# Preloaded weights and rings of eight and nine buffers in a mixture-of-experts stage, with six stores of sums ahead of the wait for scatters

**Profile.** How to read it: one execution, slowest core, us unless ns; L and a number is a source line. 1 busy time by engine, 2 the same in 40 slices (tenths; PEclk the granted TensorE clock), 3 DMA queues, 4 the chain that set the end, 5 groups by cost and what they waited for, 6 DMA issues and landing times. The chain is left out here.

```text
span 2242.6 us, 39355 instructions
## 1 busy us (share of the span) xinstructions
PE 2048.1 (91%) x12889; PEld 1530.6 (68%) x12889; DVE 1099.0 (49%) x4126; ACT 935.7 (42%) x2965; POOL 614.7 (27%) x553
## 2 busy tenths in 40 slices
PE   7999899785999899799989979879998899699999
PEld 4676577563666555466655568768886577599998
DVE  4776244475777632577754358721221565411221
ACT  3565122253777521377752135422222566333332
POOL 0677466421222100122210002222223122212212
PEclk9999899887999999999999979989999999799999
DMA  7600599875900110100000091111121910466662
GB/s 280 251 17 30 164 341 342 237 278 169 374 14 11 39 33 0 40 11 11 11 11 0 1 332 43 41 43 28 35 34 15 302 39 35 152 196 175 183 183 56
DMA packets 162510, 255.35 MB, mean 114 GB/s; under 512 B 37484, under 2 KB 125967, under 8 KB 161270
## 3 DMA queue, kind: packets, MB, share of 16 engines
q1 hardware_dynamic: 132886, 224.62, 28.7%
q0 software_dynamic: 29424, 28.21, 7.1%
HBM read 165.95 MB, written 101.04 MB: 119 GB/s over the span
## 5 line engine op out<-in xcount | busy, mean ns | idle before, releaser
L2752 ACT ACTIVATE m3e_ht<-m3e_h_bank,m3w_b 128x128 f32<-128x128 f32 x312 | 88.9, 368 | 191.9 <-PE m3e_h_bank L2724 191.9
L3360 ACT ACTIVATE la_probs<-la_probs,la_nb,la_invnorm 128x256 f32<-128x256 f32 x256 | 150.2, 594 | 0.0
L2735 PE MATMUL m3e_y_bank<-m3w_w,m3e_ht 128*128 x624 | 141.0, 380 | 0.0
L941 POOL DMA_INDIRECT m_xbuf<-m0w_rows,m0w_slots x128 | 127.2, 993 | 40.3 <-issue 36.9
L2906 ACT ACTIVATE m2e_ht<-m2e_h_bank,m2w_b 128x270 f32<-128x270 f32 x128 | 62.2, 486 | 179.3 <-PE m2e_h_bank L2871 179.2
L2699 POOL DMA_INDIRECT out<-m3e_y,m3e_dest x39 | 60.4, 1548 | 238.2 <-DVE m3e_y L2787 224.3
L2735 PEld LDWEIGHTS m3e_y_bank<-m3w_w,m3e_ht 128*128 128x128 f32 x624 | 115.8, 190 | 14.0
L2846 POOL DMA_INDIRECT m_sum<-m2e_y,m2e_dest x48 | 70.2, 1462 | 197.7 <-DVE m2e_y L2954 187.0
L2764 DVE COPY m3e_xt<-m3e_turned_bank 128x256 f32<-128x256 f32 x39 | 16.6, 425 | 217.1 <-PE m3e_turned_bank L2712 217.1
L2871 PE MATMUL m2e_h_bank<-m2e_xt,m2w_w 128*128 128x270 f32 x512 | 121.7, 396 | 0.0
L2443 POOL DMA_INDIRECT m_sum<-m0e_y,m0e_dest x64 | 98.8, 1544 | 82.6 <-DVE m0e_y L2615 57.1
(11 more groups left out here) (505 smaller groups left out, 4767.0 us busy)
## 6 DMA issues: line engine op xcount, KB each, us to landing
m3w_w<-in_m_w SPq DMA_DIRECT2D x32, 1024.0 KB, 6.6
m0w_wgu<-in_m_gu SPq DMA_DIRECT2D x32, 768.0 KB, 10.2
m_xbuf<-all_zeros SPq DMA_DIRECT2D x38, 528.0 KB, 5.9
m2w_w<-in_m_w SPq DMA_DIRECT2D x16, 1024.0 KB, 12.4
m3e_w<-in_m_w SPq DMA_DIRECT2D x15, 1024.0 KB, 5.9
m0e_wd<-in_m_down SPq DMA_DIRECT2D x32, 384.0 KB, 11.2
m_xbuf<-all_zeros SPq DMA_DIRECT2D x16, 576.0 KB, 7.3
m0w_xb<-m_xbuf SPq DMA_DIRECT2D x32, 288.0 KB, 8.0
```

Source lines behind the costliest of these rows:

```text
L941: nc.gpsimd.indirect_dma_start(k.slot_buffers[m.name][0][:, :], bass.IndirectOffsetOnAxis(ahead.slots[:, t, i:i + 1], 0), ahead.rows[t % R ...
L2735: last = nc.tensor.matmul(y_ps[t % 2][0:R, 0:D], h_t[t % 2][:, c, :], ahead.w2[:, bass.ts(e, 1), c, :].rearrange("p o f -> p (o f)"), star ...
L2752: last = nc.scalar.activation(h_t[t % 2][:, 4 * half + i, :], h_ps[t % 2][half][:, i * R:(i + 1) * R], m.act, bias=ahead.b1[:, bass.ds(e * ...
L3360: last = nc.scalar.activation(probs[u][:, hh, :], probs[u][:, hh, :], ACT.Exp, bias=nb[u][:, hh:hh + 1], scale=inv_norm[u][:, hh:hh + 1], ...
```

**Old kernel.**

| | before |
|---|---|
| median of 3 runs | 2244.62 us (2235.33 to 2250.46) |
| the profiled execution, by its own time | 2244.4 us |
| span of the profile | 2242.6 us |
| TensorE busy | 2048.1 us (91%) |
| VectorE, ScalarE, GpSimd busy | 1099.0, 935.7, 614.7 us |
| mean granted TensorE clock | 0.951 |
| DMA moved | 255.35 MB, mean 114 GB/s |

**Reference program.**

```python
x = x + L0_xattn(layernorm(x), ctx, ctx, mask)
x = x + L0_ffn(layernorm(x))     # 64 experts, top 8, capacity 128, hidden 192, and a shared expert
x = x + L1_xattn(layernorm(x), ctx); x = x + L1_ffn(layernorm(x))
x = x + L2_xattn(layernorm(x), ctx, ctx)
x = x + L2_ffn(layernorm(x))     # 8 experts, top 2, hidden 1024, with a capacity
x = x + L3_xattn(layernorm(x), ctx); x = x + L3_ffn(layernorm(x))

# L0_ffn:
topk_w, topk_ids = top_k(softmax(x @ router_w.T), 8)
topk_w = topk_w / sum(topk_w)
# each expert takes its first 128 tokens into its own buffer xb
h = silu(xb @ w_gate) * (xb @ w_up)
y = (h @ w_down) * weight        # summed back by token
out = routed + (silu(x @ ws_gate) * (x @ ws_up)) @ ws_down
```

**Modification.**

- `wgu` gets six buffers that live through `a0`; two of them lie over the fold and the values of the attention and are loaded when these have been used. `wd` gets six lasting buffers that lie over `a0`'s weights and are loaded once the folds are made.
- In `m0` four more `xb`, three more `wgu` and three more `wd` are allocated: rings of 8, 9 and 9. The first loads into them wait for nothing.
- Six of the eight pairs of x are stored to the sums before SyncE waits for the scatters, two behind the loads of `xb`.
- All zeros of the buffers are sent in one row. The output products of `a0` move from ahead of tile 0 into its cycle; tiles 0 and 1 add the bias from its float32 row, later tiles from three bfloat16 parts that make a round trip through HBM. Statistics of x come earlier in VectorE's cycles.
- `m2` loads the first fold of `a3` at its end, and the second part of turning back its last but one half stands inside the last `down`.

```diff
@@ Ahead, for M0
+            gu = 2 * DC * 2 * m.hidden
+            self.under = [s.sb("under0", [P, 16 * B * J]), s.sb("under1", [P, B * len(PROB_CHUNKS) * WIDE])]
             self.wgu = [s.sb(f"wgu{i}", [P, 2 * DC, 2 * m.hidden]) for i in range(4)]
+            self.wgu += [u[:, 0:gu].rearrange("p (c f) -> p c f", c=2 * DC) for u in self.under]
+            self.down = s.sb("down", [P, 6, 3, D])
+            self.wd = [self.down[:, i, :, :] for i in range(6)]
...
+    def load_down(self, sp, q):
+        n = len(self.wd)
+        sp.dma_start(self.wd[q % n], self.d["down"][q]).then_inc(self.wd_in[q % n], 16)
@@ low_rank_attention, sync
-                for i in range(pieces // 2):
+                for i in range(pieces):
                     zero_slots(i)
                 sp.wait_ge(split, 10)
...
-                for i in range(pieces // 2, pieces):
-                    zero_slots(i)
...
-                for q in range(len(ahead.wgu)):
+                for q in range(4):
                     ahead.load_gate_up(sp, q)
+                sp.wait_ge(kt_made, 8)
+                sp.wait_ge(fold_made, 16)
+                sp.wait_ge(rows_made, 2)
+                sp.wait_ge(wp_made, 1)
+                for q in range(len(ahead.wd)):
+                    ahead.load_down(sp, q)
+                sp.wait_ge(scored, NG * T)
+                ahead.load_gate_up(sp, 4)
+                sp.wait_ge(valued, T)
+                ahead.load_gate_up(sp, 5)
+                sp.wait_ge(ahead.sum_zeroed, 16 * 16)
+
+                def store_x(p):
+                    sp.wait_ge(shared_added, p + 1)
+                    sp.dma_start(ahead.sums[0][1 + 2 * p * P:1 + 2 * (p + 1) * P, :].rearrange("(t p) d -> p t d", p=P),
+                                 k.x[:, 2 * p:2 * p + 2, :]).then_inc(ahead.x_stored, 16)
+
+                for p in range(T // 2 - 2):
+                    store_x(p)
                 ahead.wait_scattered(sp)
                 for q in range(len(ahead.xb)):
                     ahead.load_rows(sp, q)
-                sp.wait_ge(ahead.sum_zeroed, 16 * 16)
-                for p in range(T // 2):
-                    sp.wait_ge(shared_added, p + 1)
-                    sp.dma_start(...)
+                for p in range(T // 2 - 2, T // 2):
+                    store_x(p)
@@ low_rank_attention, tensor
+                    if c == 0:
+                        output_row()
                     at(c + 2, turn)
                     at(c - 2, count)
                     at(c + 1, score, 0)
+                    if c == 0:
+                        output_fold()
                     at(c + 1, score, 1)
                     if c == -1:
                         score(0, 2)
-                        outputs()
@@ project(t)
+                    if t < 2:
+                        nc.tensor.matmul(pt_ps[2][:, D:2 * D], k.ones[0:1, :], brow[0][:, :], start=True, stop=False)
+                    else:
+                        nc.tensor.matmul(pt_ps[2][:, D:2 * D], k.ones3[:, :], bo3[:, :], start=True, stop=False)
@@ narrow_experts
-    NX, NG, ND = len(r.ahead.xb), len(r.ahead.wgu), 6
+    LOADED_X, LOADED_GU, LOADED_D = len(r.ahead.xb), len(r.ahead.wgu), len(r.ahead.wd)
...
+        r.ahead.xb += [s.sb(f"xb{i}", [P, 2, PAYLOAD]) for i in range(4)]
+        r.ahead.wgu += [s.sb(f"wgu{i}", [P, 2 * DC, 2 * F]) for i in range(3)]
+        r.ahead.wd += [s.sb(f"wd{i}", [P, 3, D])[:, :, :] for i in range(3)]
+        NX, NG, ND = len(r.ahead.xb), len(r.ahead.wgu), len(r.ahead.wd)
...
-                for q in range(NG):
-                    load_d(q)
-                for q in range(NG, npair):
+                for q in range(LOADED_X, npair):
                     load_x(q)
-                    load_gu(q)
-                    load_d(q)
+                    if q >= LOADED_GU:
+                        load_gu(q)
+                    if q >= LOADED_D:
+                        load_d(q)
@@ wide experts (m2), sync and tensor
+                if k.attention_after_m2:
+                    k.fold_ahead.load(sp, k.folded["a3"])
...
+                        if f == HC // 2 and h == NH - 1:
+                            back(h - 1, 1)
```

More of the change, by code:

```diff
@@ L230, in __init__ @@
             self.scattered = s.lasting_sems("scattered", len(self.rows))
+            gu = 2 * DC * 2 * m.hidden
+            self.under = [s.sb("under0", [P, 16 * B * J]), s.sb("under1", [P, B * len(PROB_CHUNKS) * WIDE])]
             self.wgu = [s.sb(f"wgu{i}", [P, 2 * DC, 2 * m.hidden]) for i in range(4)]
-            self.wgu_in = s.lasting_sems("wguin", len(self.wgu))
+            self.wgu += [u[:, 0:gu].rearrange("p (c f) -> p c f", c=2 * DC) for u in self.under]
+            self.wgu_in = s.lasting_sems("wguin", len(self.wgu) + 3)
+            self.down = s.sb("down", [P, 6, 3, D])
+            self.wd = [self.down[:, i, :, :] for i in range(6)]
+            self.wd_in = s.lasting_sems("wdin", len(self.wd) + 3)
             self.xb = [s.sb(f"xb{i}", [P, 2, PAYLOAD]) for i in range(4)]
-            self.x_in = s.lasting_sems("xin", len(self.xb))
+            self.x_in = s.lasting_sems("xin", len(self.xb) + 4)
             self.xbuf = k.slot_buffers[m.name][0]
@@ L298, in load_weights, with __init__, load @@
                     sp.dma_start(self.w2[:, e, :, :], d["w2"][e].rearrange("(c p) f -> p c f", p=P)).then_inc(self.weights_in, 16)
+class FoldAhead:
+    def __init__(self, k):
+        self.ctx = ExitStack()
+        s = Scope(k, self.ctx, "a3w")
+        self.fold = self.ctx.enter_context(k.nc.sbuf_tensor("a3w_fold0", [P, 16, DC, J], F32, side="right"))
+        self.c3 = self.ctx.enter_context(k.nc.sbuf_tensor("a3w_c3", [3, D], BF16, side="right"))
+        self.fold_in, self.c3_in = s.lasting_sems("in")
+    def load(self, sp, src):
+        sp.dma_start(self.fold[:, :, :, :], src.fold[:, 0]).then_inc(self.fold_in, 16)
+        sp.dma_start(self.c3[:, :], src.parts).then_inc(self.c3_in, 16)
 def x_statistics(nc, k, block):
@@ L336, in fourth_attention @@
         s = Scope(k, ctx, "a3")
-        fold, vw, c3 = s.sb("fold", [P, B, 16, DC, J]), s.sb("vw", [P, B, NC, D]), s.sb("c3", [3, D], BF16)
+        fold, vw, c3 = [k.fold_ahead.fold, s.sb("fold1", [P, 16, DC, J])], s.sb("vw", [P, B, NC, D]), k.fold_ahead.c3
         xn, xn_t = s.pair("xn", [P, D]), s.pair("xnt", [P, DC, P])
@@ L356, in fourth_attention @@
         x_ps, logit_ps, pos_ps = turned_ps[:, 0:D], out_ps[:, D:D + E], score_ps[2][:, 448:448 + E]
-        x_in, x1_in, fold_in, vw_in, c3_in = s.sems("xin", NP), s.sem("x1in"), s.sems("foldin"), s.sems("vwin"), s.sem("c3in")
+        x_in, x1_in, fold_in, vw_in, c3_in = s.sems("xin", NP), s.sem("x1in"), [k.fold_ahead.fold_in, s.sem("foldin")], s.sems("vwin"), k.fold_ahead.c3_in
         started, restat, powered, normed, turned, copied, scored = (
@@ L382, in load_x @@
                     sp.dma_start(k.x[:, 2 * p:2 * p + 2, :], pair_of(k.m2_sum, p)).then_inc(x_in[p], 16)
-                def load_fold(b):
-                    sp.dma_start(fold[:, b, :, :, :], src.fold[:, b]).then_inc(fold_in[b], 16)
                 def load_vw(b):
@@ L393, in _ @@
                     sp.dma_start(k.x[:, t, :], k.m2_sum[t * P:(t + 1) * P, :]).then_inc(sem, 16)
-                load_fold(0)
                 load_x(1)
-                sp.dma_start(c3[:, :], src.parts).then_inc(c3_in, 16)
                 load_vw(0)
@@ L399, in _ @@
                     load_x(p)
-                load_fold(1)
+                sp.dma_start(fold[1][:, :, :, :], src.fold[:, 1]).then_inc(fold_in[1], 16)
                 ahead.load_router(sp)
@@ L682, in score @@
                     for c in range(DC):
-                        last = nc.tensor.matmul(heads(score_ps[g], h0, h1), xn_t[t % 2][:, c, :], fold[:, b, h0:h1, c, :],
+                        last = nc.tensor.matmul(heads(score_ps[g], h0, h1), xn_t[t % 2][:, c, :], fold[b][:, h0:h1, c, :],
                                                 start=c == 0, stop=c == DC - 1, skip_group_check=True)
@@ L749, in fourth_attention @@
         old.close()
+    k.fold_ahead.ctx.close()
 class Experts:
@@ L792 @@
 PER_CYCLE = 7
-STAT_PAIRS = {0: (2, 3), 1: (4, 5, 6), 2: (7,)}
+STAT_PAIRS = {0: (2, 3), 1: (4, 5), 2: (6, 7)}
 def low_rank_attention(nc, k, name, d):
@@ L806, in low_rank_attention @@
         s = Scope(k, ctx, name)
-        fold, values = s.sb("fold", [P, 16, B, J]), s.sb("values", [P, B, len(PROB_CHUNKS), WIDE])
+        fold = ahead.under[0][:, :].rearrange("p (h b j) -> p h b j", h=16, b=B)
+        values = ahead.under[1][:, :].rearrange("p (b c w) -> p b c w", b=B, c=len(PROB_CHUNKS))
         drop, masked = s.sb("drop", [P, T, J], U8), s.sb("masked", [P, 6 * J])
@@ L810, in low_rank_attention @@
         wp = s.sb("wp", [P, DC, D])
-        wk, bk, bks, bv = s.sb("wk", [P, DC, P]), s.sb("bk", [P, 8]), s.sb("bks", [P, 8]), s.sb("bv", [P, 8])
-        wq, wv, bq = s.sb("wq", [P, 8, P]), s.sb("wv", [P, 8, P]), s.sb("bq", [P, 8, 16])
```

(88 more changed lines are left out.)

**Effect.** Run time went down by 0.87%.

The changed kernel takes 2224.18 us (median of 4 runs, 2223.13 to 2225.46) against 2244.93 us (4 runs) for the kernel before: 20.7 us less, a ratio of 0.9913 with a 95% interval of 0.989 to 0.9937. It lies in the predicted range and close to the predicted 2219 us.

A forecast was written before the change was run, and what follows sets the result against it. The prediction took transfers to set the pace in the 32 pairs of narrow experts, where most of the change acts. Its terms, 18 + 2 + 3 + 2 = 25 us saved, gave 2219 us, within 2202 to 2239 us.

The forecast's parts named there:

- Transfers set the pace in the narrow experts, and 5.5 MB less are worth 18 us: 32 pairs of narrow experts: transfers are the bound; moving 5.5 MB into quieter stretches saves 18 us at 303 GB/s.
- gave the rings nothing: Narrow experts: deeper rings should keep the queue fuller, but nothing was counted for this, only room left.
- Six stores ahead give back about 2 us at the seam: Seam to the experts: eight stores hold SyncE 5.67 us, TensorE idles 5.13 us; six stored earlier give about 2 us.
- The start is worth 3 us: Start, 20 to 40 us: TensorE loses 3.4 us; taking output products and bias round trip off the first tile saves 3 us.
- A stall of the first tiles by the earlier statistics: First tiles: statistics ahead of the masks stall some 5 us; part of the slower rival near 2250 us, no separate chance given.
- The end of the third experts and the fold loaded ahead are worth 2 us: Third stage's reordered end touches a 2.3 us wait, the fold loaded ahead one of 0.2 us: about 2 us together.
- the 1% that the prediction held likelier to be passed (0.58): Whole kernel: faster by over 1% had chance 0.58, within 1% 0.37, slower by over 1% 0.05.

**Why the sum of the prediction came true, and its largest term did not.**

**The main cause.** The 20.7 us between the medians are 21.2 us between the profiled spans, and 18.1 of these are three gains of TensorE that lie one behind the other up to the end of the narrow experts: 6.3 us in the first attention, nearly all from its start, 3.5 us at the seam to the experts and 8.3 us in their 32 pairs. Putting the old start back moved the begin of the experts 5.6 us later, and the kernel took 2230.11 us; putting all stores of x behind the loads of rows brought 3.6 us of idle time back, at 2226.69 us; putting the ring of token rows back to four made the pairs 7.1 us longer, at 2227.85 us (other stages with the same code were shorter in that run). Of the rest, 3.5 us came in the second attention, whose code is untouched, and the other stretches together lost 0.4 us.

**"Transfers set the pace in the narrow experts, and 5.5 MB less are worth 18 us": the direction was right, the size was not.** The step that failed is the reading of one window. The prediction took 320 to 480 us for the experts and found 5.8 matmul records per us and 138.8 us busy of 160. The experts ended at 422.7. The rest of that window belongs to the seam and the second attention, which is idle for other reasons (kernel before):

```profile
422.70:480.00 57.30, 40.72 (x208) 29.11 (x207) 37.52 (x140) 18.47 (x63) 15.56 (x21) 0.73 0.79 263
```

Inside the experts the picture is another one:

```profile
277.30:407.30 130.00, 123.55 (x926) 103.84 (x925) 55.82 (x260) 38.78 (x103) 78.76 (x52) 1.00 1.09 342
```

TensorE is idle for only 6.5 of 130 us, at full clock, with 7.1 records per us. A stretch in which TensorE is 95% busy can't give 18 us, whatever is taken from the queue. The changed kernel shows the floor: 157.08 us busy in 157.1.

The same row tells why there was something to gain at all. 342 GB/s x 130 us are 44.5 MB for 926 records; a pair is 36 records, so this is 25.7 pairs of 1.73 MB, and 1.73 MB at 342 GB/s need 5.06 us. TensorE needs 4.76 us for a pair where it doesn't wait, as two turns in the timeline of the kernel before show, and the queue lags by 0.3 us a pair:

```profile
268.69 0.66 PE L2456 MATMUL m0e_turned_bank<-all_ident,m0w_xb 128*128 128x128 f32 x4
...
273.45 0.66 PE L2456 MATMUL m0e_turned_bank<-all_ident,m0w_xb 128*128 128x128 f32 x4
...
292.82 0.66 PE L2456 MATMUL m0e_turned_bank<-all_ident,m0w_xb 128*128 128x128 f32 x4 [0.24 <-DMA m0w_xb<-m_xbuf]
```

From the ninth pair on, turned at 292.82 us, TensorE waits for token rows: 13 times, 5.9 us together.

**Bytes or depth? The prediction counted the bytes and gave the rings nothing. Neither half does it alone, and depth is the larger.** The pairs took 165.4 us with neither; 163.3 us with eight row buffers alone; 164.2 us with everything but them; 160.3 us with the rings and stores but no weights loaded ahead; 157.1 us with all. Weights that lie ready are a head start only if SyncE may go on issuing. SyncE issues rows, gate-and-up and down of a pair in this order, so the shortest ring holds all three back. With four row buffers the DMA engines stood at a share of 0.38 and 86 GB/s in the first 20 us of the stage, against 1.02 and 363 GB/s with eight, and SyncE waited 16.2 of the 20 us for a row buffer: the head start was spent as idle time of the queue. With eight row buffers alone the next shortest ring held SyncE, the four gate-and-up buffers, for which it waited 82.8 us. A row buffer is also given back late, since VectorE reads names and weights from it two steps after TensorE turned it. With this reading moved one step ahead, the same four buffers gave 160.8 instead of 164.2 us.

The Trainium skill, Perfetto Trace Analysis, Optimization Strategy, says that the same gap repeating on the engine that should be saturated can mean too few buffers for the next tile. The 13 waits agree in that more buffers were needed; with eight row buffers alone nine waits (4.5 us) were left: the gap does not tell how many rings are too short. The same section says that a kernel may have several regimes with different most-contended engines; the window that failed spanned two.

**"Six stores ahead give back about 2 us at the seam": right, and more.** Eight stores held SyncE for 5.67 us ahead of the new stage, two for 2.89 us, and TensorE's idle time fell from 5.14 to 1.63 us: 3.5 us. With all eight behind, it was 5.18 us. The prediction also counted their 1.6 MB among the bytes taken out of the stage. With all eight stores behind, SyncE had issued them before the stage began, and its pairs moved 49.3 MB in 157.0 us, against 49.2 MB in 157.1: no run had these bytes in the stage as a whole, and what they would cost there is not shown. The stage lost 4.6 MB between the two kernels, not 5.5.

**"The start is worth 3 us": half of it.** The prediction took only the idle time of 20 to 40 us. In 34 to 48 us TensorE was idle for 4.4 us, and is now for 0.5, since the output products fill waits of the first tile instead of standing ahead of it: its waits of 0.9, 1.4 and 1.7 us for VectorE are gone. By the end of the attention the lead was 6.3 us; with the old start put back in the changed kernel 5.6 us of it went. That put the products, the bias, the zeros and the statistics back together; their shares were not measured apart. A stall of the first tiles by the earlier statistics, which the prediction named as a way to end slower, did not show.

**"The end of the third experts and the fold loaded ahead are worth 2 us": about nothing.** The waits for turning back went from 2.3 to 2.1 us, and the fourth attention still began with a wait for its first normalized tile: 10.88 us where it was 11.32. The fold had not been what came last. This part was not run by itself.

**What stays open.** The second attention was 3.5 us shorter. It took 81.3 to 83.4 us in six runs and 85.1 to 85.9 us in the two whose pairs had both the short ring and the late release (the kernel before, and the changed kernel with that ring). The granted clock in its first 16 us was 0.50 (1.2 of 2.4 GHz) in four runs, two of either length, and 0.61 in the changed kernel. In the two long ones SyncE issued the first weights for it 19.5 and 20.0 us before the pairs ended, in the six others 23.6 to 34.7 us; that this is the cause is not shown. Nor was it tried why the busy time of the pairs fell by 1.9 us.

The errors of the terms cancelled, and that the sum came within 5 us is luck: 18, 2, 3 and 2 us were forecast, and 8.3, 3.5, 6.3 and at most 0.7 measured, with 3.5 that no term had. The gain of 0.9% is also below the 1% that the prediction held likelier to be passed (0.58).

**What to carry to other kernels.**

Before a rate is read from a window, find the first and last instruction of the stage in the timeline and cut the window there; then put the busy time of the engine beside it, because idle time is about the most that faster transfers can give (here 6.4 of the 8.3 us). Preloading and ring depth are one measure: count the bytes of one step, divide by the sustained rate and compare with the compute of the step; the lag per step times the number of steps is an estimate of the head start that is needed (here 0.3 us times 32 pairs, some 10 us), and every ring that the same in-order issuer serves must be deep enough to hold it. A buffer's lead is counted from its last reader, not from the engine that needed it first.

**What the runs showed of the hardware.**

In every version the queue settled at much the same rate once loads and indirect sums ran together: 337 to 344 GB/s at a DMA share of 1.09 to 1.10 over stretches of 117 to 130 us, with a load of 786 KB landing 10.1 us after its issue in the kernel before and 16.9 us after it with deep rings and no weights ahead (medians). The Trainium skill, DMA: Bandwidth & Descriptors, Specifications, gives about 358 GB/s from HBM for each core; the first 20 us of the experts moved 351 to 370 GB/s in the runs with eight row buffers, and 34 to 48 us of the changed kernel 418 GB/s, so the limit is not taken from there but from the rows, which count all that the DMA engines moved.

An in-order issuer with nothing to issue is seen in the DMA share and in the issuer's own waits, not at once in TensorE's: with the ring of token rows put back to four, TensorE was busy for all of the first 20 us of the experts, while the share was 0.38 and SyncE waited for 16.2 us, and the bill came 34 us later, in waits of TensorE from about 303 us on.

Stages with the same code vary between runs by more than some of the effects here: from the first turn of the third attention to that of its experts it was 171.4 to 172.1 us in six runs and 168.8 and 168.9 us in two. A gain of 3 us is better read from the stage than from the whole time.
